# Two bias sums in another order, and four of the eight last additions on TensorE

**Trace summary.** One profiled execution on the slowest core, in us unless ns is written; L12 is line 12 of the kernel. 1 busy time (PEld: TensorE's weight loads), 2 busy tenths in 40 slices (PEclk: granted clock), 3 DMA queues, 4 the chain that ended last, 5 costly groups with the idle time before them and its releaser, 6 DMA issues.

```text
span 512.7 us, 6327 instructions
## 1 busy us (share of the span) xinstructions
PE 436.2 (85%) x2100; PEld 252.6 (49%) x2100; DVE 391.2 (76%) x756; ACT 271.4 (53%) x450; POOL 288.7 (56%) x205
## 2 busy tenths in 40 slices
PE   0848578776786989999999999999999999998890
PEld 0524234342476453745465475456547547555560
DVE  7676488489897899879959978987995995854317
ACT  3568583472311538455753745656385385337352
POOL 3982095134748828375565837638566674645530
PEclk9969879799998899999999999999999999999996
DMA  8301947100036383292376449328536642334258
GB/s 219 107 0 31 226 134 164 42 1 0 21 101 170 98 197 69 61 238 61 75 162 170 74 98 224 45 82 193 124 81 159 173 85 51 96 67 78 20 101 248
DMA packets 46784, 55.70 MB, mean 109 GB/s; under 512 B 4832, under 2 KB 39072, under 8 KB 45728
## 3 DMA queue, kind: packets, MB, share of 16 engines
q1 hardware_dynamic: 35488, 46.38, 34.6%
q0 software_dynamic: 11264, 8.92, 11.8%
HBM read 42.44 MB, written 12.85 MB: 108 GB/s over the span
## 4 chain that ended last, share of the span: by engine, by line
PE 50%; DVE 26%; ACT 8%; DMA 6%; issue 6%; POOL 2%; SPq 1%; POOLq 0%; DVEq 0%; ACTq 0%
PE pY L1451 8%; PE pG L1439 6%; PE pU L1440 5%; PE pR L1258 5%; DVE state L600 5%; PE pR L1327 4%; DVE rs L609 3%; ACT tmp L1127 3%; PE pR L1319 3%; DVE mix L592 3%; DMA state<-v_dram 3%; PE pO L1284 2%; DVE state L625 2%; PE pG L1338 2%; PE pU L1339 2%
## 5 line engine op out<-in xcount | busy, mean ns | idle before, releaser
L495 POOL DMA_INDIRECT moe_sum<-y,idx x64 | 115.0, 1797 | 94.3 <-DVE y L806 77.6
L600 DVE TENSOR_TENSOR_SCAN state<-dec,state 128x512 f32<-128x512 f32 x64 | 91.1, 1423 | 1.2 <-POOL state L471 1.2
L1109 ACT ACTIVATE second<-pG,ex_bias 128x512 f32<-128x512 f32 x64 | 44.2, 690 | 69.4 <-PE pU L1440 69.2
L797 DVE SCALAR_TENSOR_TENSOR second<-pU,ex_bias,second 128x512 f32<-128x512 f32 x64 | 47.3, 738 | 32.6 <-PE pY L1451 23.1
L1451 PEld LDWEIGHTS pY<-second 128*128 128x128 f32 x496 | 57.4, 192 | 13.3 <-issue 7.2
L1451 PE MATMUL pY<-second 128*128 128x128 f32 x496 | 58.6, 276 | 3.6 <-DVE second L797 2.0
L609 DVE TENSOR_TENSOR rs<-r,state 128x512 f32<-128x512 f32 x64 | 45.6, 713 | 5.1 <-PE pO L1284 4.8
L483 POOL DMA_INDIRECT tmp<-row_table,idx x32 | 38.8, 1212 | 16.1 <-issue 8.9
L483 POOL DMA_INDIRECT second<-row_table,idx x32 | 36.6, 1144 | 9.3 <-issue 8.9
L507 POOL TENSOR_TENSOR gl<-second 128x512 f32<-128x512 f32 x12 | 18.4, 1534 | 35.4 <-ACT second L1092 31.6
L1258 PE MATMUL pR<-mix,w_rkvg 128*128 128x512 f32 x64 | 35.1, 648 | 0.0
(11 more groups left out here) (212 smaller groups left out, 849.3 us busy)
## 6 DMA issues: line engine op xcount, KB each, us to landing
state<-v_dram SPq DMA_DIRECT2D x8, 2048.0 KB
second<-in_ex_gu SPq DMA_DIRECT2D x16, 512.0 KB, 5.1
second<-in_ex_dn SPq DMA_DIRECT2D x16, 256.0 KB, 2.6
row_table<-xa SPq DMA_DIRECT2D x8, 288.0 KB, 9.4
state<-in_x SPq DMA_DIRECT2D x4, 512.0 KB, 5.7
v_dram<-v_sb SPq DMA_DIRECT2D x8, 256.0 KB
moe_sum<-y SPq DMA_DIRECT2D x8, 256.0 KB, 2.4
xa<-in_x SPq DMA_DIRECT2D x8, 256.0 KB, 13.8
```

The costliest lines, as they stand in the source:

```text
L495: G.indirect_dma_start(moe_sum[:, :], bass.IndirectOffsetOnAxis(ap=idx[:, e * NB + q:e * NB + q + 1], axis=0), y[:, e % 2, q, :], None, co ...
L600: V.tensor_tensor_scan(kvS[:, i, 1:SEG + 1], dec[c % 2], kvS[:, i, 1:SEG + 1], kvS[:, i, 0:1], ALU.mult, ALU.add).then_inc(scan_done, 1)
L797: V.scalar_tensor_tensor(hid[:, f, :], pU[f % 2][:, :], ex_bias[:, 1, e * NF + f:e * NF + f + 1], sg[:, f % 2, :], ALU.add, ALU.mult).then ...
L1109: A.activation(sg[:, f % 2, :], pG[f % 2][:, :], ACT.Silu, bias=ex_bias[:, 0, e * NF + f:e * NF + f + 1]).then_inc(sg_ready, 1)
```

**Old kernel.**

| what | before |
|---|---|
| time, median of 3 runs (lowest to highest) | 513.89 us (509.94 to 515.15) |
| the profiled execution: time, span of its trace | 514.51 us, 512.7 us |
| busy: TensorE, VectorE, ScalarE, GpSimd | 436.2, 391.2, 271.4, 288.7 us |
| 128 to 161 us (lists and bias sums): TensorE, VectorE, ScalarE busy | 28.88, 27.37, 7.93 us |
| 500 to 512.7 us (last stage): TensorE, VectorE, ScalarE busy; DMA share | 0.47, 9.60, 3.78 us; 0.88 |

**Task.**

```python
xn = layernorm(x)
s = attn(xn)      # token shift, r/k/v/g/decay projections, scan over time, group norm, @ Wo, + FFN
scores = sigmoid(h @ gate_w.T)                        # h: xn as 4096 rows
topk_score, topk_ids = top_k(scores.T, 512)           # each expert takes its 512 best tokens
eo = silu(h[topk_ids] @ gw + gb) * (h[topk_ids] @ up_w + up_b)
eo = eo @ down_w + down_b                             # the bias term, times the score, is the "bias sum"
m = zeros.at[topk_ids].add(eo * topk_score) + shared_expert(xn)
return x + s * silu(m)
```

**Change tried.**

`bias_sum(6)` is issued ahead of `list_group(2)` and `bias_sum(7)` behind `spread_list(1, 4)`. In the last stage, for segments 0 to 3, VectorE no longer adds x. TensorE multiplies x with the identity matrix into one PSUM bank per segment (`pG + pU`, four banks), then adds `s * silu(m)` to the same bank by a second identity product, and ScalarE copies the bank to the buffer that is stored. Segments 4 to 7 are added on VectorE as before.

```diff
+        ON_PE = NSEG // 2
 # SyncE, stores
                 for c in range(NSEG):
-                    sp.wait_ge(fin_ready, c + 1)
+                    if c < ON_PE:
+                        sp.wait_ge(fin_sum_ready, c + 1)
+                    else:
+                        sp.wait_ge(fin_ready, c + 1 - ON_PE)
                     sp.dma_start(view(out)[c], m_all[:, c]).then_inc(out_stored, 16)
 # VectorE, last stage
-                    if c:
+                    if c > ON_PE:
                         v.wait_ge(prod_ready, c)
                         V.tensor_tensor(m_all[:, c - 1], x_all[:, c - 1], s_all[:, c - 1],
                                         ALU.add).then_inc(fin_ready, 1)
 # ScalarE, last stage
                 for c in range(NSEG):
                     act.wait_ge(fin_loaded[c], 16)
                     A.activation(silu_all[:, c], m_all[:, c], ACT.Silu).then_inc(act_ready, 1)
+                    if 2 <= c < 2 + ON_PE:
+                        act.wait_ge(fin_sum_made, c - 1)
+                        A.activation(m_all[:, c - 2], (pG + pU)[c - 2][:, :].rearrange("p (b c) -> p b c", b=NB),
+                                     ACT.Copy).then_inc(fin_sum_ready, 1)
 # TensorE, lists
                 bias_sum(4)
                 bias_sum(5)
+                bias_sum(6)
                 list_group(2)
-                bias_sum(6)
-                bias_sum(7)
                 list_group(3)
                 spread_list(1, 4)
+                bias_sum(7)
                 pe.wait_ge(pY_taken, EARLY + NSEG)
                 turn_x(0)
 # TensorE, end
                 ff2(last - 1, (taken["F"], NF * last + 3))
                 ff2(last, (taken["F"], NF * NSEG))
+                pe.wait_ge(hid_ready, NSTEP)
+                pe.wait_ge(x_again, 16 * NSEG)
+                for c in range(ON_PE):
+                    X.matmul((pG + pU)[c][:, :], ident[:, :], x_all[:, c], start=True, stop=False)
+                for c in range(ON_PE):
+                    pe.wait_ge(prod_ready, c + 1)
+                    X.matmul((pG + pU)[c][:, :], ident[:, :], s_all[:, c], start=False, stop=True
+                             ).then_inc(fin_sum_made, 1)
```

More of the change, by code:

```diff
@@ L345, in build @@
         fin_ready = sem("fin_ready")
+        fin_sum_made = sem("fin_sum_made")
+        fin_sum_ready = sem("fin_sum_ready")
+        ON_PE = NSEG // 2
         out_stored = sem("out_stored")
```

**Estimate beforehand.** The prediction took the last list products on TensorE, then ScalarE's in-order wait for TensorE's new products, as the bounds: 3.5 minus 1.6, about 1.9 us slower, 515.8 us, with 511.5 to 519.0 us in 8 of 10 cases.

**Outcome.** Change in run time: +0.83%.

| what | before | after |
|---|---|---|
| time, median of 20 runs each (lowest to highest) | 514.86 us (509.94 to 517.39) | 519.42 us (514.77 to 521.66) |
| ratio to before, 95% interval | | 1.0083 (1.0057 to 1.0110) |
| the profiled execution: time, span of its trace | 514.51, 512.7 us | 514.77, 512.9 us |
| busy: TensorE, VectorE, ScalarE, GpSimd | 436.2, 391.2, 271.4, 288.7 us | 439.8, 393.1, 272.6, 288.2 us |

The kernel became slower by 0.8%, some 4.3 us. The two spans seem to deny it, for one reason: the profiled execution of after passed the stretch ahead of the change, some 130 us, 5.0 us faster than that of before (mean granted clock of TensorE there 0.91 against 0.88); executions of both sorts occur with both kernels (509.94 and 510.17 us before, 514.77 to 515.06 us after, against medians of 514.86 and 519.42 us).

A forecast was written before the change was run, and what follows sets the result against it.

The forecast's parts named there:

- The lists end 1.6 us sooner: List stage: sum 6 ends at 157.1 us, two list groups follow, and the lists end near 159.3 us, 1.6 us sooner.
- I expect most of the 1.6 us to last to the end: Behind the lists: everything there goes by their end, so most of the 1.6 us gained should reach the kernel's end.
- The sum of segment 7, in its new place, costs nothing: List stage: the sum of segment 7, 2.7 us, falls in a stretch where TensorE waited for VectorE, at no cost.
- The new work sits in front of what remains: Last stage: silu of segment 3 comes behind ScalarE's first copy, about 505.6 us; VectorE's last additions end 3.5 us later.
- its case for the other side: Lists' 1.6 us stays whole, later stores leave loads bandwidth, VectorE ends 1.6 us sooner in the last stage: 510.7 us.
- 3.5 minus 1.6: Whole kernel: 3.5 us later in the last stage less 1.6 us sooner at the lists, about 1.9 us slower.
- The last stage's term: Last stage: VectorE's last additions end near 513.1 us against 509.65 us, 3.5 us later, the last store behind them.
- the lists' term: List stage: lists end 1.6 us sooner, counted as a gain that mostly lasts to the kernel's end.

**Why the prediction was right in its direction and wrong in its size.**

The forecast was 515.8 us, 1.9 us slower, with a range up to 519.0 us; measured were 519.42 us against 514.86 us, ratio 1.0083, slower by more than twice the forecast and outside the range. Of the 3.6 us between forecast and result 1.0 us is the baseline: the forecast counted from 513.89 us, the median of three runs, where 20 runs gave 514.86 us. The main cause has two parts of nearly equal size, read from the traces behind a common mark. 2.6 us are lost where the lists end, because VectorE's first scan of segment 1 now meets five GpSimd operations in a row and takes 7.39 us in place of 1.97 us. 2.6 us are lost in the last stage, because ScalarE and the first store both wait for TensorE's new products: VectorE's last addition, and with it the last store, comes 2.6 us later, and the late first store alone would cost about 2 us of that. The timed runs of each part alone gave 0.34% (whose interval reaches down to no loss) and 0.62%, some 1.7 and 3.2 us.

**The lists end 1.6 us sooner: right.** VectorE's wait for the last list products fell from 3.36 to 1.57 us, and it read the lists 1.8 us sooner.

**"I expect most of the 1.6 us to last to the end": the step that failed.** What stands behind the lists was taken to move up as a block. But GpSimd's order did not move: its gathers ended when they had, and the five operations behind them (four products and a subtraction, 6.0 us) had only just begun when the scan came. Before, VectorE reached that point late enough for them to be half done: two products were over, and the subtraction had to wait for a mix of VectorE's. With the new order alone the kernel took 516.37 us against 515.28 us (ratio 1.0034, 0.9992 to 1.0077), its scan 7.39 us, and its last feed-forward product came 3.4 us late in the trace. With the whole change, but GpSimd held until that scan was done, the scan took 1.28 us and the kernel 514.37 us, ratio to before 0.9951 (0.9911 to 0.9992). So the collision took the forecast's gain and more. That one wait gives back more than the scan had cost, as it also spares a collision that the kernel before had, and with it TensorE's clock stays at 1.00 where it was 0.58 before and 0.54 after the change for some 4 to 5 us. How the scan's end carries on is plain in all eight traces: the last feed-forward product ends 333.7 to 334.9 us after it.

The two engines shut each other out. GpSimd's products ran at 1.25 us each while the scan stood, no slower than one that ran with VectorE idle (1.27 us), and the scan got through only when they were done. The Trainium skill, SBUF — State Buffer, sections "Who interferes with whom" and "Summary: rules for kernel authors", says that a VectorE instruction with two SBUF inputs, as this scan has, contends with a GpSimd instruction that reads SBUF, and that of the two the one issued second fully blocks until the first has finished. The traces agree with the full block. They don't show the first-come rule: by the profile the scan began 0.38 us ahead of the first product (156.45 and 156.83 us) and yet ended 1.1 us after the fifth operation. Why it let five pass, where in the kernel before it waited for one, no run here settles.

**The sum of segment 7, in its new place, costs nothing: right in the changed kernel, but under cover of the slow scan.** There TensorE still waited 4.18 us behind that sum. With GpSimd held and the scan at 1.28 us, the operand of TensorE's next product was ready at 163.67 us, but the product began at 165.49 us, behind that sum, ScalarE's copy of it and the transposes that follow.

**"The new work sits in front of what remains" in the last stage: right in its chain, 0.9 us too large, and blind to a second limit.** The first copy was forecast 4.4 us after the last feed-forward product and came after 4.3 us; the silu of segment 3 came behind it, as forecast. VectorE's end was forecast 3.5 us late and was 2.6 us late: ScalarE's copies and silus followed each other at some 0.5 us and not at 0.65 us, so that not they but VectorE itself, at work without a pause behind the silu of segment 3, set that end. The last store followed VectorE as before, and the span ended 3.0 us behind VectorE's last addition in both kernels. But curing that chain does not cure the loss: with the four copies behind ScalarE's last silu, VectorE ended 4.4 us sooner and the ratio stayed at 1.0083. The second limit is the first store. Stores are issued in order of segments, and segment 0 now waits for five identity products and a copy, 5.0 us in place of 0.0 us after the feed-forward product. Before, the stores ran beside the loads; now the loads finish alone, the DMA engines stand idle for over 2 us, and the stores cannot end sooner than some 9.2 us after their first issue, the figure of the two kernels in which VectorE ended early enough. The kernel before, with nothing changed but the first stores held 4.8 us, lost as well, ratio 1.0052 (1.0019 to 1.0084), though VectorE ended no later. With TensorE taking the last four segments in place of the first four, and the copies behind the silus, as much added work cost nothing, ratio 1.0001 (0.9956 to 1.0046): there the first store was early again and the last sum no later than before. The forecast spoke of stores that start later only as a help to the loads, in its case for the other side. Of the 2.6 us about 2 would remain by the stores' limit alone (14.2 us from the feed-forward product to the end with the copies last, 12.2 us before); the other 0.6 us, by these single traces, are VectorE's late last addition.

**The sum.** Forecast: 3.5 minus 1.6. Shown by the traces: 2.6 plus 2.6. The last stage's term was somewhat too large; the lists' term had the wrong sign. That the direction came out right is owed to the last stage's term alone.

**What to carry to other kernels.**

An engine that is freed earlier meets its neighbours at another point of their work: before booking a gain, look up what GpSimd runs at the new time, and whether a short hold of GpSimd keeps a critical VectorE instruction clear. In a last stage that streams its output, work out two ends, the last sum and its store, and the first store and the time that all stores take, for the later of the two holds: here they lay 0.6 us apart, and curing the later one alone did not make the kernel faster. Give the slow new path to the segments that are stored last, and look for a hole in the DMA row.

**What the runs showed of the hardware that was not expected.**

A VectorE scan of 128x512 that takes 1.28 us alone took 7.39 to 7.40 us in all three kernels with the new order and GpSimd unheld, standing through five GpSimd operations of 6 us that themselves lost nothing. A gather on GpSimd in the same place did not slow it: the scan begun 0.85 us into a gather of 1.22 us took 1.28 us.
